# Second half's queries and keys from densely packed weights, with the tile order of attention and feed-forward changed

### What is the reference?

```python
ada = silu(c) @ W_ada + b_ada
shift_msa, scale_msa, gate_msa, shift_mlp, scale_mlp, gate_mlp = split(ada, 6)
h = layernorm(x) * (1 + scale_msa) + shift_msa
q, k, v = split_heads(h @ W_qkv + b_qkv)
o = softmax(q @ k.T * 18 ** -0.5) @ v
x = x + gate_msa * (o @ W_proj + b_proj)
h = layernorm(x) * (1 + scale_mlp) + shift_mlp
x = x + gate_mlp * (gelu(h @ W_fc1 + b_fc1) @ W_fc2 + b_fc2)
```

### What does the change do?

The second half's q and k are computed with the 32 heads (q and k together) packed at 18 rows each: five chunks (j) of up to seven heads (126 rows), 35 matmuls instead of 56. For this the raw q/k weights are written a second time, upper part by ScalarE and lower part by GpSimd, into wdense, which lies in the place of wfc2; the loads of wfc2 wait for it. ScalarE copies the five chunks to qk_dense (in the place of h), and ten SBUF-to-SBUF transfers of SyncE bring the heads to their row groups in qkt. The host orders the q/k columns by row group. In the lists, projections of tiles 2 and 3 go to the score banks, outputs and projection of tile 3 come before the first feed-forward chunk, projections 0 and 1 and the scores of tile 2 change places, and the square roots move among GpSimd's fc2 lower parts.

```diff
+ROUND = 2 * H // 4
+SLOTS, FULL = 5, 7
+def dense_rows(j):
+    return len(range(j, 2 * H, SLOTS)) * D
+SPREADS = []
+for m in range(2 * H):
+    if m % ROUND == 0 or m % SLOTS == 0:
+        SPREADS.append([m // ROUND, m % ROUND, 1, m % SLOTS, m // SLOTS])
+    else:
+        SPREADS[-1][2] += 1
+SPREADS.sort(key=lambda run: (run[3] + run[2] - 1) // 2)
...
+            sp.wait_ge(s_w_lo, QK_LO)
+            load_fc2(0)
+            for r, e, count, chunk, slot in SPREADS:
+                sp.wait_ge(s_qk, HEADS4 // 2 + (chunk + count - 1) // 2 + 1)
+                sp.dma_start(qkt[r * GAP:r * GAP + D, 1, e:e + count, :], qk_dense[slot * D:(slot + 1) * D, chunk:chunk + count, :]
+                             ).then_inc(s_spread, 16)
             sp.wait_ge(s_ada_stored, 16)
             spread_ada(gate_a, 0, 1, s_gate_a)
+            sp.wait_ge(s_w_lo, QKV_LO)
+            load_fc2(1)
             spread_ada(mod_b, 1, 2, s_mod_b)
...
+            dense_lo(4, slice(0, P), A_LO, qk_raw[:, 0, :], A_HI)
+            dense_lo(5, slice(0, P), B_LO, qk_raw[:, 1, :], B_HI)
+            dense_lo(6, LOW, R, qk_raw[LOW, 2, :], R)
...
+            fc2_lo(0)
+            fc2_lo(1)
             roots(0, 1, 3)
+            fc2_lo(2)
             roots(1, 1, 4)
+            fc2_lo(3)
...
+            for n, (rows, upper) in enumerate(((P, A_HI), (P, B_HI), (RB, R))):
+                for raw_, to in dense_parts(qk_raw[0:rows, n, :], dense_fields[upper][0:rows]):
+                    if n < 2:
+                        last = nc.scalar.activation(to, raw_, ACT.Copy)
+                    else:
+                        last = nc.scalar.activation(to, raw_, ACT.Identity, scale=keep[0:rows, :])
+                last.then_inc(s_w_hi, 1)
...
+            def dense_q_and_k(n):
+                to = claim("qk", 1, n)
+                for j in range(2 * n, min(2 * n + 2, SLOTS)):
+                    at = j * FULL * D
+                    for k, (of_w, of_tok) in enumerate(PASSES):
...
+                        last = mm(to[0:dense_rows(j), j % 2 * HT:(j % 2 + 1) * HT], wdense[rows, of_w, at:at + dense_rows(j)],
+                                  tok[rows, of_tok, half(1)], start=k == 0, stop=k == len(PASSES) - 1)
...
             scores(0)
             late_conditioning()
+            for n in range(3):
+                dense_q_and_k(n)
             values(0)
-            second_q_and_k(0)
-            second_q_and_k(1)
             transpose_probs(0, 0)
             scores(1)
             values(1)
             transpose_probs(0, 1)
-            second_q_and_k(2)
+            weigh_values(0, 0)
             transpose_probs(1, 0)
-            second_q_and_k(3)
-            weigh_values(0, 0)
             weigh_values(0, 1)
-            scores(2)
             transpose_probs(1, 1)
             transpose_outputs(0)
             weigh_values(1, 0)
             weigh_values(1, 1)
             project(0)
             transpose_outputs(1)
+            scores(2)
+            project(1)
             values(2)
+            transpose_probs(2, 0)
             scores(3)
-            transpose_probs(2, 0)
-            project(1)
+            values(3)
             transpose_probs(2, 1)
             weigh_values(2, 0)
             weigh_values(2, 1)
             transpose_probs(3, 0)
-            values(3)
             transpose_probs(3, 1)
             transpose_outputs(2)
             weigh_values(3, 0)
+            weigh_values(3, 1)
+            project(2)
+            transpose_outputs(3)
             transpose_second_norm(0)
-            weigh_values(3, 1)
             transpose_second_norm(1)
-            project(2)
+            project(3)
             pe.wait_ge(s_w_lo, FC1_LO)
-            up(0, 0, 2)
-            transpose_outputs(3)
-            up(0, 2, 6)
-            project(3)
-            up(0, 6, 8)
+            up(0, 0, 8)
```

More of the change, by code:

```diff
@@ L48 @@
 WARM_UP, WARM_UP_MORE, WARM_UP_ROWS = 6, 8, 2
+ROUND = 2 * H // 4
[9 more added lines that the diff above has]
+SPREADS.sort(key=lambda run: (run[3] + run[2] - 1) // 2)
 RING = 3
[L52 to L55, removed]
+RING_ORDER = ([("qk", 0, c) for c in range(3)] + [("ada",), ("qk", 1, 0), ("qk", 1, 1), ("qk", 1, 2), ("v", 0), ("v", 1)]
+              + [("ot", 0), ("pr", 0), ("ot", 1), ("pr", 1), ("v", 2), ("v", 3), ("ot", 2), ("ot", 3), ("ln", 0), ("ln", 1)]
+              + [("fc1", 0, c) for c in range(8)] + [("ln", 2), ("fc1", 0, 8), ("fc2", 0), ("fc2", 1), ("ln", 3)]
               + [("fc1", 1, c) for c in range(FC)] + [("fc2", 2), ("fc2", 3)])
+OF_SCORES = [("pr", 2), ("pr", 3)]
 LATE_KINDS = LATE // C
@@ L70, in block_program @@
         wqk = sb("wqk", [P, 5, 2 * H * GAP], F32R)
-        heads = [wqk[:, n, :].rearrange("p (h e) -> p h e", e=GAP)[:, :, 0:D] for n in range(5)]
+        heads = [wqk[:, n, :].rearrange("p (c r e) -> p c r e", r=4, e=GAP)[:, :, :, 0:D] for n in range(5)]
         gaps = wqk[:, :, :].rearrange("p n (h e) -> p (n h) e", e=GAP)[:, :, D:GAP]
@@ L76, in block_program @@
         wfc2 = sb("wfc2", [P, 2, FC, C], F32R)
+        wdense = wfc2[:, :, :, :].rearrange("p a c n -> p (a c n)")[:, 0:5 * SLOTS * FULL * D].rearrange("p (n m) -> p n m", n=5)
+        dense_fields = [wdense[:, n, :].rearrange("p (j s d) -> p j s d", s=FULL, d=D) for n in range(5)]
         raw = sb("raw", [P, FC * C])
@@ L164, in bank @@
                 return pv_ps
+            if use in OF_SCORES:
+                return score[OF_SCORES.index(use)]
             return ring[RING_ORDER.index(use) % RING]
@@ L195, in half, with by_head, dense_parts @@
             return slice(g_ * HT, (g_ + 1) * HT)
+        def by_head(a):
+            return a.rearrange("p (r c d) -> p c r d", r=4, d=D)
+        def dense_parts(of, *to):
+            whole = (FULL - 1) * SLOTS
+            first = [of[:, 0:whole * D].rearrange("p (s j d) -> p j s d", j=SLOTS, d=D)] + [a[:, :, 0:FULL - 1, :] for a in to]
+            last = [of[:, whole * D:].rearrange("p (j d) -> p j d", d=D)] + [a[:, 0:2 * H - whole, FULL - 1, :] for a in to]
+            return first, last
         LOW = slice(P // 2, RB)
-        QKV_LO, FC1_LO = 6, 9
+        QK_LO, QKV_LO, FC1_LO = 6, 9, 12
         block = ctx.enter_context(nc.Block())
@@ L290, in lo, with dense_lo @@
                 last.then_inc(s_w_lo, 1)
-            def by_head(a):
-                return a.rearrange("p (h d) -> p h d", d=D)
+            def dense_lo(count, rows, lower, of, upper):
+                pool.wait_ge(s_w_hi, count)
+                pool.wait_ge(s_w_lo, count - 1)
+                for raw_, to, up_ in dense_parts(of, dense_fields[lower][rows], dense_fields[upper][rows]):
+                    last = pool.tensor_tensor(to, raw_, up_, ALU.subtract)
+                last.then_inc(s_w_lo, 1)
             lo(1, heads[A_LO], by_head(qk_raw[:, 0, :]), heads[A_HI], 1, 2)
@@ L299, in _ @@
             lo(3, heads[R][LOW], by_head(qk_raw[LOW, 2, :]), heads[R][LOW], 3, 2)
[L300 to L305, removed]
+            dense_lo(4, slice(0, P), A_LO, qk_raw[:, 0, :], A_HI)
+            dense_lo(5, slice(0, P), B_LO, qk_raw[:, 1, :], B_HI)
+            dense_lo(6, LOW, R, qk_raw[LOW, 2, :], R)
+            lo(7, wv[:, A_LO, :], v_raw[:, 0, :], wv[:, A_HI, :], 7)
+            lo(8, wv[:, B_LO, :], v_raw[:, 1, :], wv[:, B_HI, :], 8)
+            lo(9, wv[LOW, R, :], v_raw[LOW, 2, :], wv[LOW, R, :], 9)
+            lo(10, wfc1[:, A_LO, :], fc1_raw[:, 0, :], wfc1[:, A_HI, :], 10, 4)
+            lo(11, wfc1[:, B_LO, :], fc1_raw[:, 1, :], wfc1[:, B_HI, :], 11, 4)
+            lo(12, wfc1[LOW, R, :], fc1_raw[LOW, 2, :], wfc1[LOW, R, :], 12, 4)
             def fc2_lo(n):
-                lo(10 + n, wfc2[:, 1, n, :], fc2_raw[:, n, :], wfc2[:, 0, n, :], 10 + n // 3)
+                lo(FC1_LO + 1 + n, wfc2[:, 1, n, :], fc2_raw[:, n, :], wfc2[:, 0, n, :], FC1_LO + 1 + n // 3)
             def g_lower(c):
@@ L380, in t1_hi_second_rest, with take_qk, take_dense @@
                 nc.scalar.activation(tok[0:RW, R, half(1)], ht1_place(1, 2), ACT.Copy).then_inc(s_t1_hi, 1)
-            def take_qk(g_, c):
-                act.wait_ge(ready["qk"], g_ * HEADS4 // 2 + c + 1)
-                nc.scalar.activation(qkt[:, c::HEADS4 // 2, half(g_)], bank("qk", g_, c)[:, :].rearrange("p (k t) -> p k t", k=2),
+            def take_qk(c):
+                act.wait_ge(ready["qk"], c + 1)
+                nc.scalar.activation(qkt[:, 0, c::HEADS4 // 2, :], bank("qk", 0, c)[:, :].rearrange("p (k t) -> p k t", k=2),
+                                     ACT.Copy).then_inc(s_qk, 1)
+            def take_dense(n):
+                act.wait_ge(ready["qk"], HEADS4 // 2 + n + 1)
+                chunks = slice(2 * n, min(2 * n + 2, SLOTS))
+                rows, count = dense_rows(2 * n), chunks.stop - chunks.start
+                nc.scalar.activation(qk_dense[0:rows, chunks, :],
+                                     bank("qk", 1, n)[0:rows, 0:count * HT].rearrange("p (k t) -> p k t", k=count),
```

(90 more changed lines are left out.)

23 lines of the change are left out of this document (9 added, 14 removed).

### What did one profiled run look like?

One profiled execution on the slowest core, in us unless ns is written; L12 is line 12 of the kernel. 1 busy time (PEld: TensorE's weight loads), 2 busy tenths in 40 slices (PEclk: granted clock), 3 DMA queues, 4 the chain that ended last, 5 costly groups with the idle time before them and its releaser, 6 DMA issues.

```text
span 95.6 us, 2394 instructions; the slowest of 8 cores (93.1 to 95.6 us)
## 1 busy us (share of the span) xinstructions
PE 84.4 (88%) x935; PEld 73.5 (77%) x935; DVE 60.0 (63%) x158; ACT 54.5 (57%) x116; POOL 44.1 (46%) x63
## 2 busy tenths in 40 slices
PE   3986799797999999999975799999999999999960
PEld 1325499683999998888853578998898999999950
DVE  5855798699604606987959773389859434641531
ACT  1696561781886676996784356776560219990000
POOL 6920677270399300098485000499889990000000
PEclk9999999999999999999999555999999999999999
DMA  1999999999996039899920000000000000200132
GB/s 29 293 213 292 278 218 208 213 210 267 214 226 251 26 115 197 188 218 243 214 78 3 0 0 0 7 0 0 0 0 0 0 0 7 62 0 0 31 92 65
DMA packets 5679, 10.65 MB, mean 111 GB/s; under 512 B 662, under 2 KB 3870, under 8 KB 5572
## 3 DMA queue, kind: packets, MB, share of 16 engines
q1 hardware_dynamic: 5648, 10.49, 46.2%
q10 hardware_dynamic: 20, 0.02, 0.2%
HBM read 9.76 MB, written 0.74 MB: 110 GB/s over the span
## 4 chain that ended last, share of the span: by engine, by line
PE 59%; DMA 18%; DVE 9%; ACT 4%; SPq 4%; issue 1%; POOL 1%; ACTq 0%
DMA ada_space<-in_w_late 18%; PE ring L853 15%; PE ring L1015 10%; PE ring L860 7%; PE ring L991 5%; PE score L947 3%; PE ring L918 3%; PE pv L971 3%; PE pt L957 3%; PE ring L993 3%; SPq L214 2%; PE ring L847 2%; PE ring L929 2%; DVE u_tmp L649 2%; DVE h L652 1%
## 5 line engine op out<-in xcount | busy, mean ns | idle before, releaser
L853 PE MATMUL ring<-tok,wfc 128*128 128x256 f32 (+1 forms) x126 | 17.2, 294 | 0.1
L853 PEld LDWEIGHTS ring<-tok,wfc 128*128 128x128 f32 (+1 forms) x126 | 16.2, 196 | 0.8 <-ACT g L431 0.4
L289 POOL TENSOR_TENSOR wfc<-fc_raw,wfc 128x288 fp32r<-128x288 f32 (+1 forms) x12 | 9.5, 823 | 13.3 <-ACT wfc L367 8.8
L1015 PE MATMUL ring<-wfc,g_hi 128*128 128x288 f32 x72 | 14.6, 298 | 0.0
L860 PE MATMUL ring<-tok,wqk 128*128 128x256 f32 (+1 forms) x98 | 13.7, 286 | 0.7 <-ACT tok L372 0.7
L860 PEld LDWEIGHTS ring<-tok,wqk 128*128 128x128 f32 (+1 forms) x98 | 12.5, 189 | 1.2 <-issue 1.2
L1015 PEld LDWEIGHTS ring<-wfc,g_hi 128*128 128x128 f32 x72 | 11.5, 189 | 0.0
L311 POOL TENSOR_TENSOR g_lo<-g,g_hi 128x256 fp32r<-128x256 f32 x9 | 7.0, 784 | 9.8 <-ACT g_hi L435 9.8
L431 ACT ACTIVATE g<-ring 128x256 f32<-128x256 f32 x18 | 6.9, 382 | 7.0 <-PE ring L853 5.3
L1015 PE MATMUL ring<-wfc,g_lo 128*128 128x288 f32 x36 | 10.7, 296 | 0.0
L606 DVE TENSOR_REDUCE row_max<-score 128x8 f32<-128x512 f32 x8 | 5.5, 686 | 5.4 <-PE score L947 5.4
(11 more groups left out here) (124 smaller groups left out, 165.7 us busy)
## 6 DMA issues: line engine op xcount, KB each, us to landing
ada_space<-ada_scratch SPq DMA_DIRECT2D x8, 288.0 KB, 7.4
ada_space<-in_w_late SPq DMA_DIRECT2D x1, 1296.0 KB, 17.2
raw<-in_w_fc SPq DMA_DIRECT2D x3, 432.0 KB, 14.7
fc_raw<-in_w_fc SPq DMA_DIRECT2D x2, 576.0 KB, 18.7
ada_space<-in_w_early SPq DMA_DIRECT2D x1, 648.0 KB, 6.8
x_sb<-in_x SPq DMA_DIRECT2D x2, 288.0 KB, 5.5
raw<-in_w_qk SPq DMA_DIRECT2D x2, 288.0 KB, 7.9
fc_raw<-in_w_fc SPq DMA_DIRECT2D x1, 441.0 KB
```

Of the source, the lines that this page charges most:

```text
L289: last = pool.tensor_tensor(to[:, part], of[:, part], upper[:, part], ALU.subtract)
L853: return mm(to[0:count, 0:HT], w[rows, of_w, channels], tok[rows, of_tok, half(g_)], start=k == 0, stop=k == len(PASSES) - 1)
L1015: last = mm(to[:, 0:C], a[:, c, cols(t % TH)], wfc2[:, w, c, :], start=c == 0 and a is g_hi and w == 0, stop=c == FC - 1 and a is g_lo)
```

### How fast was the old version?

| | before |
|---|---|
| time, median of 3 | 97.4 us (96.75 to 101.92) |
| the profiled execution | 97.4 us; span of its slowest core 95.6 us (cores 93.1 to 95.6) |
| PE matmul busy | 84.4 us (88%), 935 matmuls |
| DVE / ACT / POOL busy | 60.0 / 54.5 / 44.1 us |
| granted clock | 0.5 of full in slices 23 to 25 of 40 (about 52.6 to 59.8 us), else full |
| DMA | 10.65 MB, queue q1 46.2% |

### Faster or slower?

New time over old: 1.0541, so slower.

The changed kernel takes 105.58 us, median of 12 runs (101.84 to 108.74); the kernel before, run beside it, 97.32 us (96.42 to 101.92). The ratio is 1.0541, 95% interval 1.0462 to 1.0619: slower. The ratio is taken over undisturbed runs only (two of the twelve of the changed kernel, 101.84 and 102.80 us), and so is smaller than that of the medians.

A forecast was written before the change was run, and what follows sets the result against it. The prediction took TensorE as the bound from 22 us on and summed 97.4 - 2.5 (fewer matmuls) - 2.9 (idle time and low clock won) + 2.3 (new waits) = 94.3 us, with 91.5 to 98.0 as the range.

The forecast's parts named there:

- the old gap: Stretch before the feed-forward part in the kernel before: TensorE busy 4.47 of 7.00 us, clock down to 0.86, then 0.66.
- The stage and its bound: From 22 us on TensorE was taken as the bound, nearly always busy after the late conditioning weights land at 22.1 us.
- 2.5 us from 21 matmuls fewer: Second half's q and k: 35 matmuls at 4.2 us instead of 56 at 6.70 us, 2.5 us saved, all on the path.
- The second weight copy before the late weights land: Copies of three times 0.69 us (ScalarE) and 1.48 us (GpSimd) fit after 15 us; dense chunks start near 24 us.
- The ten transfers hide: The ten transfers have until about 38 us, as tile 2's scores move behind tile 0's projection; expected to hide.
- Half of the 5.9 us of idle time and low clock is won, as tile 3's work fills the gap: Before the feed-forward part: 2.5 us idle plus 3.4 us low clock; tile 3's outputs and projection there win 2.9 us.
- 2.3 us of new waits: Attention part: q/k chunks no longer cover the softmax latencies of tiles 0 to 3, costing an estimated 2.3 us.
- The rival: Without q/k filler TensorE waits through tiles 1 to 3, clock halves over some 8 us: about 99.8 us, chance 0.16.

### Why was the prediction wrong?

The forecast was 94.3 us, faster; the kernel takes 105.58, slower by a ratio of 1.0541 (1.0462 to 1.0619).

**The main cause** is the new order of the last two tiles' work, in two places. First, VectorE works its list in order, and the change put the normalising of tile 2's outputs ahead of the second half of tile 3's softmax. VectorE waits 1.65 us there for TensorE, and TensorE then waits 2.25 us for tile 3's probabilities. Second, TensorE's list put the outputs and the projection of tile 3 ahead of the second norm, for which the feed-forward part waits. With both put back, and all else as changed, the ratio to the kernel before fell from 1.0541 to 1.0142 (0.9982 to 1.0303). With all new orders but the old q/k product, in a kernel without the transfers and without their wait, it was 1.0701 (1.0577 to 1.0826). So the orders of the last tiles make the loss, not the dense product.

With VectorE's two lines exchanged and nothing else, the ratio fell to 1.0391 (1.0311 to 1.0470), about 1.5 us of 97.3; the larger part of the gain by the ratio came only with tile 3's work put back as well. On cores at full clock the time from the start of tile 3's softmax to the first gelu was 14.1 us as changed (13.6 us with all new orders but the old q/k product), 12.9 us with the two lines exchanged, and 11.6 us with the rest put back.

**The low clock** had no term in the sum beyond the old gap, and it took up to 6.4 us more of the slowest core's span (103.9 us at a mean clock of 0.901, against 97.5 us at 0.997 in the same execution). Seven of eight cores fell to the 1.2 GHz level between 48 and 66 us. So did seven of eight in the kernel before, for a shorter time: the stretch times the missing share of the clock gives 1.7 to 3.4 us of TensorE's time there and 3.4 to 5.2 us after the change, both estimates. With VectorE's two lines exchanged, two of eight fell before 66 us. That the longer idle time brings the longer fall is likely but only argued, and 3.4 us of the slowest core's loss came before 30 us, from a cause that no run shows.

**The stage and its bound** were named wrongly: "from 22 us on TensorE is the bound". It looked so in the kernel before, where TensorE was busy without a gap up to 42 us. But what the feed-forward part waits for is the second norm of tile 0, and that comes at the end of a chain on VectorE and ScalarE. With the last orders put back and the gate rows sent first, VectorE was busy 9.52 of the 10 us from 44 to 54 us, and the second norm's transposes started at 53.28 us, in the kernel before at 53.21.

**2.5 us from 21 matmuls fewer.** The size was right: 35 matmuls took 4.38 us where 56 had taken 6.70. The step "all of it on the path" failed. With the last orders put back and the gate rows sent first, the kernel with the dense product spanned 93.1 us on a core at full clock, the kernel before 93.1 us, and its ratio was 1.0131 (1.0004 to 1.0258): nothing of it reached the end. The new opening has the scores of tile 2 start at 40.17 us in that kernel, where they started at 36.13 us before, and VectorE idle in between (busy 3.05 of 6 us from 36 to 42 us, before 4.89). The dense product was not tried with every order of before, the opening too; what it would bring there stays open.

**The second weight copy before the late weights land.** Right, or nearly: it took ScalarE 2.4 us (forecast 2.1) and GpSimd 5.1 us (forecast 4.4), up to 22.5 us. The dense product started at 24.99 us, where 24 was forecast, right behind the late conditioning, with a wait of 0.54 us for the tokens' lower part.

**The ten transfers hide.** Their data did: in the changed kernel the scores of tile 2 did not wait for them on the core read, and with the gate rows sent first, and so the transfers begun at 30.43 instead of 27.54 us, they waited 0.2 us. Their issue did not. Ten issues of 0.70 us held SyncE from 27.5 to 35.1 us, and the gate rows, next in its list, reached VectorE 2.35 us late. Sent ahead, they moved tile 3's transposes from 54.10 to 52.49 us. Alone the edit gave no gain in the ratio (1.0568, 1.0400 to 1.0736), but on cores with the clock low for about as long the first gelu came about 1.5 to 2 us earlier. It is at most a second, smaller cause: once the orders of the last tiles were put back its removal won nothing clear of noise (1.0142 to 1.0131).

**Half of the 5.9 us of idle time and low clock is won, as tile 3's work fills the gap.** Wrong, and with the wrong sign. That work was put ahead of the second norm in TensorE's list, and at full clock it is 25.0 us from the first gelu to the last either way, though the chunks between had lost that work. As far as the waits show, the pace there is that of GpSimd's lower parts, busy 6.00 of the 6 us from 60 to 66 us in the kernel before. Taken out from between these chunks the work left TensorE waiting there (with VectorE's two lines exchanged, 4.88 of 6 us busy on a core, with 0.72 of full clock in the next 6). Put back after that exchange, together with the order that the other engines' lists need for it, it took the ratio from 1.0391 to 1.0142.

**2.3 us of new waits.** Far too small. At nearly full clock the waits cost 4.4 us more than all that was saved (97.5 against 93.1 us of span, one core each). They were taken for the softmax latency that the moved q/k chunks no longer cover; the largest, 2.25 us at tile 3's transposes, goes to 0.26 to 0.60 us by an exchange of two lines of VectorE's list, with no chunk put back.

**The rival** had the effect right, TensorE waiting and falling to the low clock, but not the cause: it blamed the missing q/k chunks between tiles 1 to 3, and with VectorE's two lines exchanged TensorE was busy 9.03 of the 10 us from 44 to 54 us without them. It was priced at 99.8 us, and its chance of 0.16 was too small. What would have led to the cause was the order of VectorE's list, line by line against the moment at which each item can start: the normalising of tile 2's outputs can't start before ScalarE has copied tile 2's transposed probabilities and TensorE has multiplied them with the values (51.3 us), while the second half of tile 3's softmax could have started at 49.7 us and started at 51.98.

The Trainium skill, page "PSUM — Partial Sum Buffer", section "Engine vs sequencer instructions", has it that the queues of ScalarE, VectorE and GpSimd are strict FIFO. By that rule an item that waits holds back a ready one behind it; the trace agrees, with the second half of tile 3's softmax started at 51.98 us on scores that were complete at 47.93. The Trainium skill's page "TensorE: Matmul & The Clock Gate", section "What's actually happening", states that the throttled clock is the default and that activity releases it; the traces agree only in part. With the pair as changed the clock fell on seven of eight cores before 66 us, with the pair exchanged on two of eight; but in the kernel before, with TensorE busy 7.36 of the 10 us from 44 to 54 us on the core that kept its clock, it fell on the seven others as well.

### What carries over to other kernels?

When work is taken off one engine, or moved, walk through the lists of the other engines: an item that needs a fresh result of TensorE must not stand ahead of one whose operands are already there. Work that looks like filler in an idle stretch may be what keeps TensorE busy, and its clock up, where another engine sets the pace; leave it between the chunks that wait. Many small transfers cost their issues even when their data hides, so put what others wait for ahead of them in the queue.

### What did the runs show of the hardware?

- The clock falls on some cores of one execution and not on others, in six of the eight kernels here; in the other two it fell on all. Seven of eight fell between 48 and 60 us in the kernel before, seven of eight between 48 and 66 us in the changed one, two of eight before 66 us with two lines of VectorE's list exchanged.
- A core can lose its clock early as well: the slowest core of the changed kernel was at half clock from 22 to 28 us, and 35 matmuls took it 6.22 us instead of 4.38.
- The time is that of the unluckiest of eight cores. The same program spanned 97.5 us on one core and 103.9 on another in one execution, at 0.997 and 0.901 mean granted clock.
- One SBUF-to-SBUF issue on SyncE took 0.70 us (median of ten, longest 0.86) for sizes from 18 to 90 KB, and rows issued behind the ten reached their reader 1.1 to 3.0 us late, by the core.
